# Reordered bridge and tail of an expert layer, attention and BitLinear kernel on eight cores

## The diff under test

It has these parts. (1) The first gelu of the last slice is issued on ACT one iteration earlier, ahead of the wait for the mix of the slice before. (2) The last value chunk is rounded by DVE behind the last norm of the bridge and converted by ACT after the first copy of the transposed rows; POOL zeroes the query buffer after its two powers. (3) The masked adapter operand is made between the scales and the reciprocal of the last key tile, and PE multiplies it ahead of that tile's transpose. (4) The first query transpose stands in the middle of the second query projection. (5) The DMA queue waits for the fourth row of key scales before it issues the second weight load and the fifth row. (6) The first output projection is issued in one piece, and the first matmul of the second one ahead of the last products. (7) The last heads' output is scaled inside the first norm of the last layer. (8) The second tile's x copy is on ACT instead of DVE, ahead of the fourth powers.

```diff
--- before.py
+++ after.py
@@ -139,9 +139,10 @@
     SPREAD_AT = 9
     BIASED_AT = {f: (2 * f, 2 * f + 1) for f in range(EARLY // 2)}
     MAXIMA_AT = {2: (0, 4), 4: (4, 3), 5: (12, 4), 6: (7, 3), 7: (10, 2)}
-    ROUND_AT = {9: ((7, 2), (9, 2)), 10: ((11, 1), (0, 2)), 11: ((2, 2),), 12: ((4, 2), (6, 1)), 13: ((12, 2),), 14: ((14, 2),)}
+    ROUND_AT = {9: ((7, 2), (9, 2)), 10: ((11, 1), (0, 2)), 11: ((2, 2),), 12: ((4, 2), (6, 1)), 13: ((12, 2),)}
+    LAST_CHUNK_OF_V = (14, 2)
     MAXIMA = 2 * len(MAXIMA_AT) - 1
-    CHUNKS_OF_V = [x for f in sorted(ROUND_AT) for x in ROUND_AT[f]]
+    CHUNKS_OF_V = [x for f in sorted(ROUND_AT) for x in ROUND_AT[f]] + [LAST_CHUNK_OF_V]
     with ExitStack() as ctx:
         m = Memory(nc, ctx)
         X, CTX = c["x"], c["ctx"]
@@ -382,7 +383,7 @@
 
             def load_scales(head):
                 if head == 0:
-                    sp.wait_ge(vr_s, len(CHUNKS_OF_V))
+                    sp.wait_ge(vr_s, len(CHUNKS_OF_V) - 1)
                 if head == 1:
                     sp.wait_ge(wabs_s, 2 * CHUNKS)
                 if head == 3:
@@ -473,11 +474,11 @@
                     v_bias(t)
                 if f + 1 < FB:
                     low_w2(f + 1)
+            for n in range(2 * QT, 3 * QT):
+                power(n)
             pool.wait_ge(vr_s, len(CHUNKS_OF_V))
             pool.wait_ge(h_s, 2 * FB)
             pool.memset(qz.bitcast(F32), 0.0).then_inc(qz_s, 1)
-            for n in range(2 * QT, 3 * QT):
-                power(n)
 
         def scalar(act):
             def high(to, of):
@@ -594,11 +595,15 @@
                 abs_sum(n)
             act.preload_act_table(ACT.Gelu_apprx_tanh)
             act.wait_ge(ffn_b_in, 32)
-            for f in range(FB):
+            def first_gelu(f):
                 act.wait_ge(h_s, f * 2 + 1)
                 if f >= 2:
                     act.wait_ge(down_s, f - 1)
                 act.activation(GE[:, f % 2, 0, :], PH[:, f % 2, 0:TQ], ACT.Gelu_apprx_tanh, bias=BIAS1[:, f:f + 1]).then_inc(g_s, 1)
+
+            for f in range(FB):
+                if f + 1 < FB:
+                    first_gelu(f)
                 if f >= 2:
                     k_copied(f - 2)
                 if f == SPREAD_AT:
@@ -613,18 +618,17 @@
                 act.wait_ge(h_s, f * 2 + 2)
                 act.activation(GE[:, f % 2, 1, :], PH[:, f % 2, 0:TQ], ACT.Gelu_apprx_tanh, bias=BIAS1[:, f:f + 1]).then_inc(g_s, 1)
                 for chunk in ROUND_AT.get(f - 1, ()):
-                    if f + 1 < FB:
-                        v_steps(CHUNKS_OF_V.index(chunk))
+                    v_steps(CHUNKS_OF_V.index(chunk))
                 for n in range(EARLY_ABS + f * LOOP_ABS, EARLY_ABS + (f + 1) * LOOP_ABS):
                     if n < 2 * CHUNKS:
                         abs_sum(n)
+                if f == FB - 2:
+                    first_gelu(FB - 1)
                 act.wait_ge(mx_s, f + 1)
                 high(MIXS[:, f % 2, 0, :], MIX[:, :]).then_inc(mh_s, 1)
                 if f + 1 < FB:
                     high_w2(f + 1)
             act.preload_act_table(ACT.Exp)
-            for chunk in ROUND_AT[FB - 2]:
-                v_steps(CHUNKS_OF_V.index(chunk))
             k_copied(TT - 2)
             act.wait_ge(*of_pe("key_scales_transposed"))
             act.copy(SKT[:, :, :], blocks(KP[:, 0, 0:2 * P], P)).then_inc(of_act_s, 1)
@@ -632,6 +636,8 @@
             for j in range(QT):
                 act.wait_ge(z2p_s, j + 1)
                 act.copy(ZQ[:, :, j * P:(j + 1) * P], blocks(PH[:, j, :], P)).then_inc(zq_s, 1)
+                if j == 0:
+                    v_steps(len(CHUNKS_OF_V) - 1)
             def queries_copied(t, heads):
                 act.wait_ge(qz_s, 1)
                 act.wait_ge(qtr_s, t + 1)
@@ -703,7 +709,7 @@
                 at = v_slot(t)
                 dve.tensor_tensor(c["v"][:, at:at + n, :].bitcast(I16), v_raw(t, n), RVB.unsqueeze(1).to_broadcast([P, n, D]), ALU.mult).then_inc(vr_s, 1)
 
-            def head_steps(product, b, scales, scale, added, scales_ready=None):
+            def head_steps(product, b, scales, scale, added, scales_ready=None, between=None):
 
                 heads = blocks(QK[:, :], HD)
                 dve.tensor_tensor(QK[:, :], product, b[:, :], ALU.add).then_inc(added[0], 1)
@@ -712,16 +718,17 @@
                 st.then(dve.tensor_scalar(scales, am[:, :], scale / QMAX, 1e-8, ALU.mult, ALU.max))
                 if scales_ready is not None:
                     dve.sem_inc(scales_ready, 1)
+                    between()
                 st.then(dve.reciprocal(rq[:, :], scales))
                 if scale != 1.0:
                     st.then(dve.tensor_scalar(rq[:, :], rq[:, :], scale, None, ALU.mult))
                 st.then(dve.tensor_tensor(blocks(KR[:, :], HD), heads, bcast(rq[:, :], HD), ALU.mult))
 
-            def k_steps(t):
+            def k_steps(t, between=None):
                 dve.wait_ge(pk_s, t + 1)
                 if t >= 1:
                     dve.wait_ge(ki_s, t)
-                head_steps(kp(("k", t)), BK, SKA[:, :, t], 1.0, (kf_s, t + 1), sk_s if t == TT - 1 else None)
+                head_steps(kp(("k", t)), BK, SKA[:, :, t], 1.0, (kf_s, t + 1), sk_s if t == TT - 1 else None, between)
                 if t >= 2:
                     dve.wait_ge(ktr_s, t - 1)
                 dve.tensor_copy(KI[:, t % 2, :], KR[:, :]).then_inc(ki_s, 1)
@@ -869,13 +876,15 @@
                     dve.tensor_scalar(SI[:, :], SG[:, 0, :], iw[:, 1:2], None, ALU.mult).then_inc(iw_s, 1)
                     st.settle()
                     st.then(dve.tensor_scalar(c["mw"][:, 4:5], c["mw"][:, 2:3], 1.0 / F, None, ALU.mult))
-            k_steps(TT - 1)
-            dve.wait_ge(t2_s, FB)
-            st.did(dve.scalar_tensor_tensor(TA[:, 1, :], PT2[:, TQ:2 * TQ], LORA_SCALE, MT[:, 1, :], ALU.mult, ALU.mult))
-            st.did(dve.scalar_tensor_tensor(TA[:, 0, :], PT2[:, 0:TQ], LORA_SCALE, MT[:, 0, :], ALU.mult, ALU.mult))
-            st.settle()
-            st.then(dve.tensor_tensor(TA[:, 1, :], TA[:, 1, :], RB[:, :], ALU.mult))
-            dve.tensor_tensor(TA[:, 0, :], TA[:, 0, :], TA[:, 1, :], ALU.add).then_inc(t2r_s, 1)
+            def second_adapter():
+                dve.wait_ge(t2_s, FB)
+                st.did(dve.scalar_tensor_tensor(TA[:, 1, :], PT2[:, TQ:2 * TQ], LORA_SCALE, MT[:, 1, :], ALU.mult, ALU.mult))
+                st.did(dve.scalar_tensor_tensor(TA[:, 0, :], PT2[:, 0:TQ], LORA_SCALE, MT[:, 0, :], ALU.mult, ALU.mult))
+                st.settle()
+                st.then(dve.tensor_tensor(TA[:, 1, :], TA[:, 1, :], RB[:, :], ALU.mult))
+                dve.tensor_tensor(TA[:, 0, :], TA[:, 0, :], TA[:, 1, :], ALU.add).then_inc(t2r_s, 1)
+
+            k_steps(TT - 1, second_adapter)
             for j in range(QT):
                 dve.wait_ge(ffn_s, j + 1)
                 st.then(dve.scalar_tensor_tensor(X[:, j, :], ACC[:, j, :], top[:, j, 0:1], X[:, j, :], ALU.mult, ALU.add))
@@ -883,6 +892,7 @@
                     normalise(2 * QT + j - 1)
                 statistics(2 * QT + j)
             normalise(3 * QT - 1)
+            v_rounded(*LAST_CHUNK_OF_V)
 
             def query_steps(t):
                 dve.wait_ge(pq_s, t + 1)
@@ -1129,24 +1139,25 @@
             for n in range(2):
                 last = pe.transpose(KP[:, 0, n * P:(n + 1) * P], SKA[:, n * (H // 2):(n + 1) * (H // 2), :].rearrange("p h t -> p (h t)"), c["ident"][:, :])
             last.then_inc(of_pe_s, 1)
-            k_transpose(TT - 1)
             pe.wait_ge(t2r_s, 1)
             for j in range(QT):
                 pe.wait_ge(q_in, 48)
                 pe.matmul(ACC[:, j, :], TA[:, 0, j * P:(j + 1) * P], B2[:, :], start=False, stop=True).then_inc(ffn_s, 1)
+            k_transpose(TT - 1)
+
+            def query_transpose(t):
+                pe.wait_ge(qi_s, t + 1)
+                steps_transpose((PH[:, 0, :], ACC[:, 1, :])[t], KI[:, t, :]).then_inc(qtr_s, 1)
+
             for t in range(QT):
                 pe.wait_ge(z_s, 2 * QT + t + 1)
                 z_transpose(PH[:, t, :], t, z2p_s)
                 pe.wait_ge(zq_s, t + 1)
                 for k in range(KB):
+                    if t == 1 and k == 2:
+                        query_transpose(0)
                     last = pe.matmul(ACC[:, t, :], ZQ[:, k, t * P:(t + 1) * P], WQ[:, k, :], start=(k == 0), stop=(k == KB - 1))
                 last.then_inc(pq_s, 1)
-
-            def query_transpose(t):
-                pe.wait_ge(qi_s, t + 1)
-                steps_transpose((PH[:, 0, :], ACC[:, 1, :])[t], KI[:, t, :]).then_inc(qtr_s, 1)
-
-            query_transpose(0)
             return query_transpose
 
         return {"engines": (sync, gpsimd, scalar, vector, tensor), "queries": (qca_s, qcd_s), "key_scales_out": sk_out,
@@ -1224,6 +1235,7 @@
             sp.dma_start(c["wp"][:, :, :], a["Wp"].rearrange("(k p) n -> p k n", p=P)).then_inc(wp_in, 16)
             load_scales(2)
```

(28 more changed lines are left out.)

## What the kernel has to compute

```python
x = x + fp8_cross_product(layernorm(x), ctx)           # 128x128 and 1x128 block scales
x = x + experts(layernorm(x), ...)                     # 8 experts, top 2, low-rank adapters, gelu
x = x + int8_attention(layernorm(x), ctx, ...)         # 16 heads of 32, 2048 keys
x = x + bitlinear_ffn(layernorm(x), ...)               # ternary weights, int8 activations

# experts
a = gelu((x @ W1 + b1)[:, None, :] + t1 @ B1 * 2)
ca = a * combine[:, :, None]
t2 = einsum('tef,erf->ter', ca, A2)
out = ca.sum(1) @ W2 + combine.sum(-1, keepdims=True) * b2 + einsum('ter,edr->td', t2, B2) * 2

# attention: q, k, v are rounded to 127 steps (q and k by row and head, v by column)
attn = softmax(q @ k.T); attn = round(attn / s) * s    # s = row maximum / 255
out = (attn @ v) @ Wp + bp

# last layer, twice: norm, activation to int8, ternary weight
h = square(relu(bitlinear(x, w1, g1)))
y = bitlinear(h, w2, g2)
```

## Baseline

| | before |
|---|---|
| median of 3 runs | 387.94 us (384.85 to 401.94) |
| the profiled execution, its own time | 384.97 us |
| its span, slowest core (core 1) | 382.9 us |
| spans of the eight cores | 370.4 to 382.9 us |
| PE, DVE, ACT, POOL busy | 82%, 77%, 57%, 51% |
| granted TensorE clock of core 1 from 219 to 232 us, in the bridge | 0.87 |
| the same from 365 to 383 us, at the end | 0.81 |

### One profiled run, no edit

One profiled execution on the slowest core, in us unless ns is written; L12 is line 12 of the kernel. 1 busy time (PEld: TensorE's weight loads), 2 busy tenths in 40 slices (PEclk: granted clock), 3 DMA queues, 4 the chain that ended last, 5 costly groups with the idle time before them and its releaser, 6 DMA issues. The chain is left out here.

```text
span 382.9 us, 6217 instructions; the slowest of 8 cores (370.4 to 382.9 us)
## 1 busy us (share of the span) xinstructions
PE 313.7 (82%) x2223; PEld 211.7 (55%) x2223; DVE 295.7 (77%) x543; ACT 218.1 (57%) x356; POOL 195.4 (51%) x262
## 2 busy tenths in 40 slices
PE   0799978999899885989999767497788788896875
PEld 0343657887677664768876523154465556672332
DVE  0495858579994998959999844978899999946682
ACT  1066451665555455155664611688699899981751
POOL 1006399387876745445675410368566567642210
PEclk9999999999999999899999889979899999999869
DMA  6989910345438732117220079919959698100001
GB/s 72 347 295 284 220 49 0 111 110 176 111 105 228 234 109 71 22 46 244 73 68 2 0 223 274 339 68 261 354 195 298 214 332 322 56 3 0 1 0 57
DMA packets 17295, 57.20 MB, mean 149 GB/s; under 512 B 2288, under 2 KB 3056, under 8 KB 14192
## 3 DMA queue, kind: packets, MB, share of 16 engines
q1 hardware_dynamic: 17264, 56.80, 48.6%
HBM read 56.14 MB, written 0.66 MB: 148 GB/s over the span
## 5 line engine op out<-in xcount | busy, mean ns | idle before, releaser
L1316 DVE CUSTOM_DVE_ANT_0 d_scores<-d_ps,key_scales_bcast 128x1024 f32<-128x1024 f32 x64 | 75.6, 1217 | 7.1 <-DMA key_scales_bcast<-s_skT 3.7
L314 POOL TENSOR_TENSOR f_ffn_low<-f_ffn,f_w_high 128x512 fp32r<-128x512 f32 x32 | 47.6, 1492 | 57.0 <-ACT f_w_high L484 56.7
L1285 ACT ACTIVATE d_steps<-d_scores,d_bias,query_scales 128x2048 uint16<-128x2048 f32 x32 | 67.2, 2100 | 6.6 <-POOL d_bias L1263 6.5
L1382 PE MATMUL d_ps<-key_stepsT,query_stepsT 128*128 128x512 bf16 x128 | 40.3, 402 | 15.4 <-DVE d_max L1316 13.3
L1402 PE MATMUL d_pp<-identb,d_steps 128*128 128x128 bf16 x512 | 36.8, 225 | 4.8 <-DVE d_stepsT L1340 4.1
L945 PE MATMUL f_kp<-wv,ctxT 128*128 128x512 f32 x56 | 27.1, 639 | 10.9 <-DMA wv<-in_Wkv 10.9
L1402 PEld LDWEIGHTS d_pp<-identb,d_steps 128*128 128x128 bf16 x512 | 30.6, 100 | 8.4 <-DVE d_stepsT L1340 5.3
L1262 POOL TENSOR_SCALAR d_minus_largest<-d_max,d_minus_sq 128x1 f32<-128x1 f32 x32 | 11.9, 372 | 38.7 <-DVE d_max L1316 38.2
L484 ACT CAST f_w_high<-f_ffn 128x512 fp32r<-128x512 f32 x32 | 19.8, 619 | 17.0 <-DMA f_ffn<-in_ffn 16.9
L908 PE MATMUL f_kp<-f_wk_low_high,f_ctx_split 128*128 128x512 f32 x64 | 26.6, 415 | 3.4 <-DVE qk L709 3.0
L1412 PEld LDWEIGHTS d_po<-value_steps,d_stepsT 128*128 128x128 f16 x512 | 20.4, 97 | 14.3 <-DVE d_stepsT L1340 2.9
(11 more groups left out here) (291 smaller groups left out, 847.7 us busy)
## 6 DMA issues: line engine op xcount, KB each, us to landing
key_scales_bcast<-s_skT SPq DMA_DIRECT2D x16, 1024.0 KB, 12.2
f_ffn<-in_ffn SPq DMA_DIRECT2D x16, 640.0 KB, 5.8
values_and_weights<-in_w1T SPq DMA_DIRECT2D x8, 512.0 KB, 6.4
values_and_weights<-in_w2T SPq DMA_DIRECT2D x8, 512.0 KB, 7.0
d_w<-in_w1T SPq DMA_DIRECT2D x4, 1024.0 KB, 9.8
d_w<-in_w2T SPq DMA_DIRECT2D x4, 1024.0 KB, 9.3
ctxT<-in_ctxT SPq DMA_DIRECT2D x3, 1024.0 KB, 12.8
ctxT<-in_ctxT SPq DMA_DIRECT2D x4, 256.0 KB, 8.5
```

Of the source, the lines that this page charges most:

```text
L314: return eng.tensor_tensor(out.bitcast(F32R), x, y, ALU.subtract)
L1285: act.activation(PI[:, j, :], S[:, j, :], ACT.Exp, bias=nb[:, w, j:j + 1], scale=c["sq"][:, w % QT, HG * (w // QT) + j:HG * (w // QT) + j ...
L1316: dve.tensor_tensor_reduce(S[:, j, h * HALF:(h + 1) * HALF], PS[:, u % 2, :], SK[:, head % RING, h * HALF:(h + 1) * HALF], 1.0, -3.0e38, A ...
L1382: last = pe.matmul(PS[:, h, q * 512:(q + 1) * 512], Q[:, w % QT, w // QT, j, :], K[:, w // QT, at:at + 512], start=True, stop=True)
```

## Timing with the edit

The kernel now needs 1.4% less time.

| | before | after |
|---|---|---|
| median of four runs each | 386.39 us | 378.97 us |
| ratio of the two, 95% interval | | 0.9857 (0.9817 to 0.9897) |
| the profiled execution, its own time | 384.97 us | 379.68 us |
| its span, slowest core | 382.9 us (core 1) | 377.5 us (core 4) |
| spans of the eight cores | 370.4 to 382.9 us | 364.7 to 377.5 us |

The ratio is 1.43% or 5.5 us of 386.4 us, and its interval reaches from 4.0 to 7.1 us. That is less than 2%, and clear of noise. The ratio compares only executions in the chip's faster state, so that of 401.94 us isn't in it, and it isn't the ratio of the two medians, which are 7.4 us apart.

A forecast was written before the change was run, and what follows sets the result against it. No engine is full; a chain through DVE, ACT and PE sets the pace in two places. Gains of 3.3 us before attention and 2 us at the end, together 5 to 5.5 of 387.94 us, gave 382.0 us, range 377.5 to 386.0.

The forecast's parts named there:

- Bridge: Between expert layer and attention, first scores at about 238 us: three gains were to bring 3.3 us before attention.
- the earlier gelu: Last slice: PE stood 2.18 us; gelu issued earlier and 1.2 us rounding off DVE bring the last mix about 1 us earlier.
- the adapter operand ahead of the last key tile's reciprocal, rounding and cast: Last key tile before attention: the operand no longer stands behind work from 217.53 to 218.75 us, gaining 1.2 us.
- the query transpose in the middle of the second projection: Before first scores: the transpose at 236.26 us has its operand at about 234.8, so gains some 1.3 us.
- The moved rounding: Before attention, on DVE: the 1.2 us value rounding falls into time in which DVE waits for the projection.
- Attention only shifts: Attention: it should only move in time, as its waits for key scales hang on DVE's own progress.
- End: From the last head to the last layer: earlier output, less costs in norm and copy, was to give 2 us.
- The projection in one piece: Last heads: two projection matmuls brought forward cost the transposes about as much as they give the norm (1.4 us).
- The output inside the norm: Last layer's first norm: last heads' output, at 350.17, comes about 2.7 us earlier, costing that norm 0.3 us.
- The copy of the second tile on ACT: Last layer: the 0.42 us copy, on ACT ahead of the fourth powers, puts about 0.6 us on the path.
- The strongest way to slower: Held weight load and fifth scale row collide with next heads' rows; second hidden product starts 1.6 us later, lower clock: 389.5 us.
- The clock at the end: Last layer: the granted clock (0.81) can move either way with the shape of PE's pauses, 2 us or so.

## Review

### Why the prediction was right, and which steps of it missed

The kernel became 5.5 us faster (ratio 0.9857, interval 0.9817 to 0.9897; 0.9852 when it was measured again), and 5 to 5.5 us had been forecast. The cause is the sum of two chains that were shortened at two places where no engine is full: 3.1 us in the bridge from the expert layer to attention, and 2.1 us from the last scores to the end, both read as distances within a core. With only the changes in the bridge the kernel took 3.2 us less than before (ratio 0.9917), with only those in the tail 4.4 us less with a wide interval (1.7 to 7.1 us). The forecast's one number, 382.0 us, was 3 us above the median of 378.97 us and within its range. Its parts don't add up to it: 1.0, 1.2 and 1.3 us are 3.5 us and were booked as 3.3, while 2.7 less 0.3 and 0.6 us are 1.8 and were booked as 2; and 387.94 less their 5.3 us is 382.6.

**Bridge.** Forecast were about 1 us through the earlier gelu and the value rounding taken off DVE, 1.2 us through the adapter operand ahead of the last key tile's reciprocal, rounding and cast, and 1.3 us through the query transpose in the middle of the second projection. Measured were 0.82 us (the last mix follows the one before it in 3.07 instead of 3.89 us), 1.21 us (the rest of the 2.03 us from 11.01 to 8.98 us between mix and residual) and 1.11 us (7.10 to 5.99 us from the query sum to the first scores): 3.14 us. They add up because the three stand one behind the other on a single chain. No run makes one of the three changes without the others; their sizes are read from the distances.

The earlier gelu let PE go on after 0.57 us where it stood 2.18 us before. The last mix waited for the second gelu in both kernels, 0.52 us before and 0.96 us after. So the value rounding of 1.22 us, which ended before that wait, was not what held the mix; an estimate from these numbers is that, left in its place, it would have taken back 0.26 us (1.22 less 0.96).

The earlier gelu also has a price that the forecast didn't have. ACT now stands at the gelu, waiting for PE, with the cast of the previous mix behind it. In the first profile of the changed kernel that costs nothing, as the gelu starts 0.3 us ahead of the mix. But over six profiles with this bridge the last mix came 3.30 to 3.98 us behind the one before it, instead of 3.07 us, in 12 of 48 cores, and in two of them the whole 0.82 us was gone; in the 16 cores with the bridge of before it came after 3.9 us in all. In one of the two, with the second tile's copy back on DVE, the mix stands at 208.54 us, but ACT gets PE's product for the gelu only at 209.56 us and casts the mix at 209.93 us, 1.39 us behind it instead of 0.46 us.

The query transpose had its operand at about 234.8 us and ran at 236.26 us, behind the last four matmuls of a product that nothing needed so early. The Trainium skill (PSUM — Partial Sum Buffer, section "Engine vs sequencer instructions") says that matmuls start and complete in program order. The trace agrees: the transpose ran right behind the projection in both kernels, and only its place in the program moved it.

**The moved rounding.** It was said to fall into time in which DVE waits for the projection. It did: 1.22 us from 224.11 us, and DVE waited 3.47 us behind it.

**Attention only shifts.** Held. From first to last scores it takes 90 to 98 us, by core and run, in every kernel measured, and the medians (94.2 us before, 93.2 and 93.4 in two profiles of the changed kernel, 95.2 with only the bridge changed) don't follow the change. Between cores the waits for key scales range from nothing to 5.7 us. That spread helps to set which core is the slowest one, and probably is much of why the whole is known only to 1.6 us; no run shows how much.

**End: the total was right, the shares were not.** The total of 2 us was made of 2.7 us through the earlier output of the last heads, 0.3 us lost in the norm, 0.6 us lost through the copy on ACT, and nothing for the projection in one piece. The fixed gain was 2.12 us (43.94 to 41.82 us at full clock), but its terms were others:

- The projection in one piece was called worthless, since it delays the last transposes as much as it helps the norm. It gave 1.37 us: the first norm starts 10.38 instead of 11.75 us behind the last scores. The last heads' products did end 0.9 us later behind the last scores (12.9 instead of 12.0 us), but the output made of them isn't due until 3.2 us into that norm, and DVE doesn't wait for them there, so their delay costs nothing. This step failed.
- The output inside the norm was forecast at 2.7 us less 0.3 us, and gave 1.09 us. With the output behind the norm again, and the rest as changed, the second tile's norm starts 17.49 us behind the last scores instead of 16.41 us. The output itself is 1.64 us earlier relative to the norm, and 3.0 us earlier relative to the last scores, as the projection's 1.37 us come on top. PE takes up almost 0.6 us of the 1.64: it is still in the second projection when the output is ready at 343.31 us, and transposes it 0.66 us later, where before it stood waiting and did so within 0.05 us. The norm grew by 0.12 us, not 0.3 us (4.52 to 4.64 us from its start to its last rounding). This step was mis-sized.
- The copy of the second tile on ACT was forecast to cost 0.6 us on the path and costs 0.34 us: with the copy back on DVE the end takes 41.48 us at full clock. 43.94 less 1.37 and 1.09 us is 41.48 us, so these three terms close the sum.

PE's transpose of the last output, core 1 before and core 4 after:

```profile
350.50 0.33 PE L1698 MATMUL e_ptr<-ident,attention_out 128*128 128x128 f32 x1 [2.23 <-DVE attention_out L1333]
```

```profile
343.97 0.27 PE L1711 MATMUL e_ptr<-ident,attention_out 128*128 128x128 f32 x1
```

**The strongest way to slower came half true.** It had two parts. The first was a collision of the held weight load and fifth row with later rows. It isn't there: without the wait in the DMA queue attention took 93.7 us and with it 93.4 us in the median core, and the seventh block of scores waited for its scales in no core of either. The time itself (381.57 us without, 381.63 us with) is too spread to say more. The second was a second hidden product that starts 1.6 us later, into a lower clock. That happens: with the copy on ACT, the product starts 1.5 us later, behind a pause of PE of 2.0 us, and takes 5.0 to 5.3 us instead of 3.63 us in 5 and 7 of 8 cores in two profiles. Over all profiles it was slow in 27 of the 40 cores with the pause of 2.0 us and in none of the 24 in which the pause was 0.5 to 1.3 us. These two lines are from the slowest core of the changed kernel, the second hidden product and the last output product:

```profile
353.27 5.29 PE L1742 MATMUL e_ph<-ctxT,x_stepsT 128*128 128x512 bf16 x16 [2.01 <-ACT x_stepsT L1537]
...
367.75 6.55 PE L1771 MATMUL e_py<-ctxT,e_h_stepsT 128*128 128x512 bf16 x16 [0.83 <-DVE e_h_stepsT L1531]
```

The last product is on the path to its end. It took 3.61 us in all eight cores before, and 6.55 us here.

**The clock at the end, said to move either way by 2 us or so, moved both ways.** The first hidden product was slow (4.3 to 5.3 us) in 6 of 8 cores before and again with only the bridge changed, with one core more in each at 3.9 and 4.1 us, and in none of 48 cores of six profiles with the projection in one piece (3.4 to 3.63 us). This line is from the slowest core before:

```profile
353.27 5.27 PE L1729 MATMUL e_ph<-ctxT,x_stepsT 128*128 128x512 bf16 x16 [0.68 <-ACT x_stepsT L1527]
```

What differs ahead of it is how long PE stands for the last heads' output: 2.2 us in all 16 of the former cores, and 0.9 us or not at all in the 48. The shorter pause and the kept clock go together; no run changes the pause alone. Keeping this product fast gives up to 1.7 us (5.3 less 3.6). Against that, the last output product, fast in all 16 of the former cores, was slow in 3 of 8 and 7 of 8 of the two profiles of the changed kernel; with the same tail it was slow in 2 of 8 cores on the bridge of before and in none of 8 without the wait in the DMA queue, so its number isn't fixed by the tail. So the end, 46.25 us in the median core before, took 42.55 us in one profile and 44.1 us in the other. The granted clock of three stretches of the changed kernel's slowest core shows where the loss lies (us, busy time of PE, its loads, DVE, ACT and POOL, granted clock, DMA):

```profile
337.00:353.00 16.00, 12.36 (x87) 6.18 (x86) 10.97 (x27) 8.22 (x12) 4.42 (x12) 1.00 0.00 1
353.00:365.00 12.00, 9.58 (x47) 4.34 (x48) 8.43 (x23) 8.18 (x9) 1.48 (x4) 0.86 0.00 1
365.00:377.00 12.00, 7.75 (x32) 3.15 (x32) 3.35 (x5) 1.01 (x1) 0.00 (x0) 0.72 0.11 44
```

Full clock (2.4 GHz) up to 353 us, then parts at the lower level (1.2 GHz): 0.86, with the second hidden product behind its pause of 2.01 us, and 0.72, with the last output product behind one of 0.83 us. The first output product between them, behind a pause of 1.17 us, ran at full clock (3.40 us), and the pause of 0.83 us stands ahead of the last output product in every core of every profile, fast or slow, so the length of the last pause alone doesn't decide. Before, the products at the lower level were the ones ahead of these, the first hidden product and the first output product (5.27 and 6.58 us in core 1).

The Trainium skill (TensorE: Matmul & The Clock Gate, section "Part 1: The HAM clock gate") says that TensorE's clock is gated down by default, that activity releases it, and that the same work can meet the change at different points from run to run. The traces agree, from core to core of one run: the same sixteen matmuls took 3.61 us in one and 5.3 or 6.55 us in others.

What stays open: whether the copy on ACT makes the kernel slower as a whole. With it on DVE the ratio was 0.9786 (0.9736 to 0.9836), and the intervals overlap. Open too is what decides whether the last output product is slow in none or in seven of eight cores.

### What to carry to other kernels

In a stretch where no engine is full, list what each instruction on the chain truly needs, and look for instructions that stand ahead of it in its engine's order and serve something later: here a mix copy, a reciprocal and cast, and half a projection, worth 0.8, 1.2 and 1.1 us. When work is brought forward and something else is delayed, ask when the delayed result is next used before you book the two against each other; the projection here gave 1.4 us because its victim had slack. An instruction brought forward can hold up what now stands behind it: the early gelu cost its gain, in part or in whole, in a quarter of the cores. Measure such changes as distances between two instructions within a core, over all cores of more than one profile: at 0.02 us they are some eighty times sharper than the time of the slowest of eight cores, and one profile alone showed no core of that quarter.

### What was not expected of the hardware

Sixteen 128x512 bf16 matmuls took 3.61, 5.3 or 6.55 us at one place of one program, by core. What a slow product costs depends on whether the chain waits for its end: slow first output products in 6 of 8 cores, with the copy on DVE, left the end at 41.5 to 42.7 us, while slow last ones, with the copy on ACT, put it at 44.0 to 45.7 us. And the stretch of the first query projection in the bridge came in three lengths, about 8.3, 10.0 and 11.3 us, before and after the change: in three cores of the kernel before its matmuls took 3.70, 5.40 and 6.59 us at a granted clock of 1.00, 0.87 and 0.77 in the 13 to 15 us around them.
